# Reordering a fused adaLN + linear attention + MLP + MoE layer: the MLP slot of the steady step, the first step, and the order of units in the last MoE phase

## The edit

Steady step: the first LayerNorm of m is cut in two, `m_u` (subtract the mean, times 1 + ca), which now waits for the mean and not for `rstd`, and `m_h(m, q)`, one q ahead of the MoE unit in slot 6 and one behind it. In slot 5 VectorE makes `u2T_h` and `u2T_l` of q = 0 ahead of `c_hidden`, and TensorE starts the first two MLP products with their `u2T_h` parts (`a_f1_pair`). GpSimd runs `inv_std("x1")` ahead of `c_lo` and `inv_std("x")` ahead of `p_hb`. ScalarE's half of `a_norm2` moves from slot 4 to slot 5. `a_gate` waits for each half of `h2T` by itself. VectorE computes `x1` of the last tile ahead of the state sum.

First step: ScalarE copies the modulation rows out of PSUM, `m_u` and `m_h` on VectorE replace normalise on ScalarE and VectorE and the scale and shift on GpSimd for m = 0 and 2, the keys' ELU comes ahead of the queries', and `rest_of_setup`, `p_hb`, `p_norm` and the transposes of `y2` change places.

Last MoE phase (step 7): in its second half the shared unit comes first and goes to a bank of psR, and the low half of the last unit's `hid` is made by VectorE. The index functions `unit` and `shared_bank` replace `n // ALLU, n % ALLU` and psC throughout.

```diff
...
+def unit(c, n):
+    if c == LAST and n >= ALLU:
+        return 1, (n - ALLU - 1) % ALLU
+    return n // ALLU, n % ALLU
+def shared_bank(c, q):
+    return psR[:, q, :] if c == LAST else psC[:, :]
 def wide(row, n=TILES):
...
+    def a_f1(s, i):
         q, j = i // FC, i % FC
         if j == 0:
             pe.wait_ge(u2hi, 2 * s + q + 1)
             pe.wait_ge(u2lo, 2 * s + q + 1)
-        if c is not None and i == 0:
-            pe.wait_ge(silu_done, 2 * ALLU * c + MLP_SLOT)
-        if c is not None and i == 1:
-            pe.wait_ge(gu_ready, 2 * UNITS * c + MLP_SLOT)
-        if i >= 2:
-            pe.wait_ge(gelu_done, 2 * FC * s + i - 1)
+        pe.wait_ge(gelu_done, 2 * FC * s + i - 1)
         product((psA, psB)[i % 2][:, :], f1_h[:, j, :], f1_l[:, j, :], u2T_h[:, q, :],
                 u2T_l[:, q, :]).then_inc(f1_ps, 1)
+    def a_f1_pair(c, s):
+        pe.wait_ge(u2hi, 2 * s + 1)
+        for j, bank in enumerate((psA, psB)):
+            if c is not None and j == 0:
+                pe.wait_ge(silu_done, 2 * ALLU * c + MLP_SLOT)
+            if c is not None and j == 1:
+                pe.wait_ge(gu_ready, 2 * UNITS * c + MLP_SLOT)
+            pe.matmul(bank[:, :], f1_h[:, j, :], u2T_h[:, 0, :], start=True, stop=False)
+            pe.matmul(bank[:, :], f1_l[:, j, :], u2T_h[:, 0, :], start=False, stop=False)
+        pe.wait_ge(u2lo, 2 * s + 1)
+        for j, bank in enumerate((psA, psB)):
+            pe.matmul(bank[:, :], f1_h[:, j, :], u2T_l[:, 0, :], start=False, stop=True).then_inc(f1_ps, 1)
     def a_f2(s, i):
...
-            pe.wait_ge(hid_ready, 2 * ALLU * c + n)
-            product(psC[:, :], w1_h[:, uu, :], w1_l[:, uu, :], h2_h[:, q, :], h2_l[:, q, :]).then_inc(w1_ps, 1)
+            if c != LAST:
+                pe.wait_ge(hid_ready, 2 * ALLU * c + n)
+            product(shared_bank(c, q), w1_h[:, uu, :], w1_l[:, uu, :], h2_h[:, q, :], h2_l[:, q, :]).then_inc(w1_ps, 1)
             return
...
                         c_comb(c, n)
                     if i >= 2:
                         a_f2(s, i - 2)
+                    if c is None and i == 2 * FC - 1:
...
+                if c is not None:
+                    a_y2T(s, 0)
+                else:
                     p_transpose(p, 0)
-                    p_transpose(p, 1)
                 a_y2T(s, 1)
                 if c is None:
+                    p_transpose(p, 1)
                     p_qk(p, 0)
...
+        for i in range(first, last):
+            b = row_order[i]
+            act.wait_ge(s_modr_ps, i + 1)
+            act.activation(modr[:, :, b, :], banks[b][:, 0:3 * D].rearrange("p (r d) -> p r d", r=3),
+                           ACT.Copy).then_inc(s_modr_cp, 1)
...
-    m_norm(0, 0)
     tables_of(ACT.Exp)
+    modulation_copies(0, NSEQ)
     p_norm(0, 0)
     for q in range(2):
...
-                if c is None:
-                    act.wait_ge(s_weights, 3)
                 for i in range(2 * FC):
                     a_gelu(s, i)
                     if i == 1 and c is not None:
                         c_hi(c, n - 1)
-                    if i == 2 and c is None:
-                        p_norm(p, 0)
-                    if i == 5 and c is None:
-                        m_norm(m, 0)
-                    if i == 6:
+                    if i == (6 if c is not None else 5):
                         a_y2(s, 0)
                 if c is not None:
...
     def m_scale(m, q):
-        pool.wait_ge(u_ready, 2 * m + q if m else 1)
+        pool.wait_ge(u_ready, 2 * m + q)
         pool.tensor_tensor(u[:, q, :, :], u[:, q, :, :], modrow(ROW_CA, m, q), ALU.mult).then_inc(u_scaled, 1)
     def m_shift(m, q):
-        pool.wait_ge(u_scaled, 2 * m + q if m else 1)
+        pool.wait_ge(u_scaled, 2 * (m - 1) + q + 1)
         pool.tensor_tensor(h[:, q, :, :], u[:, q, :, :], modrow(ROW_SA, m, q), ALU.add).then_inc(h_ready, 1)
...
-    pool.wait_ge(s_modr, 1)
-    m_scale(0, 0)
-    m_shift(0, 0)
...
         for n in range(2 * ALLU + 2):
-            if c is not None and 1 <= n <= 2 * ALLU:
-                c_lo(c, n - 1)
             if s is not None and n == 4:
                 inv_std("x1", s)
+            if c is not None and 1 <= n <= 2 * ALLU - (c == LAST):
+                c_lo(c, n - 1)
+            if m is not None and n == MLP_SLOT and c is not None:
+                inv_std("x", m)
             if p is not None and n == MLP_SLOT and c is not None:
                 p_hb(s, p, 0)
                 p_hb(s, p, 1)
-            if m is not None and n == MLP_SLOT and c is not None:
-                inv_std("x", m)
             if s is not None and n == MLP_SLOT:
                 if c is None:
                     pool.wait_ge(u2_ready, 1)
                     for k in range(2, len(SPLITS)):
                         split_lo(k)
                     pool.wait_ge(s_wlo, len(SPLITS))
-                    inv_std("h", 1)
-                    inv_std("x", m)
+                    p_hb(s, p, 0)
+                    p_hb(s, p, 1)
                 if s in (0, 2):
                     pool.wait_ge(s_modr, NSEQ // 2 + (2 if s else 1))
                 a_gate_x1(s, 0)
                 a_mix(s, 0)
                 a_gate_x1(s, 1)
                 a_mix(s, 1)
-            if c is None and n == MLP_SLOT:
-                p_hb(s, p, 0)
-                p_hb(s, p, 1)
-            if c is None and n == 7:
-                m_scale(m, 0)
-                m_shift(m, 0)
-                m_scale(m, 1)
+                if c is None:
+                    inv_std("h", 1)
+                    inv_std("x", m)
             if s is not None and n == 9:
                 inv_std("X", s)
-            if c is None and n == 11:
-                m_shift(m, 1)
...
-    def m_h(m):
-        dve.wait_ge(rstd_done["x"], m + 1)
+    def m_u(m):
+        dve.wait_ge(mv_done["x"], m + 1)
         for q in range(2):
             for t in range(TILES):
                 k = q * TILES + t
                 last = dve.scalar_tensor_tensor(out=u[:, q, t, :], in0=xa[:, q, t, :], scalar=mv["x"][:, k, 0:1],
                                                 in1=modr[:, ROW_CA, seq(m, q), :], op0=ALU.subtract, op1=ALU.mult)
-            last.then_inc(u_ready, 1)
-        dve.wait_ge(hb_ready, 2 * m)
-        for q in range(2):
-            dve.wait_ge(u_ready, 2 * m + q + 1 - 1)
-            for t in range(TILES):
-                k = q * TILES + t
-                last = dve.scalar_tensor_tensor(out=h[:, q, t, :], in0=u[:, q, t, :], scalar=rstd["x"][:, k:k + 1],
-                                                in1=modr[:, ROW_SA, seq(m, q), :], op0=ALU.mult, op1=ALU.add)
-            last.then_inc(h_ready, 1)
-    def p_stats(p, q, halves=None):
-        dve.wait_ge(h_ready, halves or 2 * p + q + 1)
+            if m or q:
+                last.then_inc(u_ready, 1)
+    def m_h(m, q):
+        dve.wait_ge(rstd_done["x"], m + 1)
+        if m:
+            dve.wait_ge(hb_ready, 2 * m)
+        dve.wait_ge(u_ready, 2 * m + q if m else 1)
+        for t in range(TILES):
+            k = q * TILES + t
+            last = dve.scalar_tensor_tensor(out=h[:, q, t, :], in0=u[:, q, t, :], scalar=rstd["x"][:, k:k + 1],
+                                            in1=modr[:, ROW_SA, seq(m, q), :], op0=ALU.mult, op1=ALU.add)
+        last.then_inc(h_ready, 1)
...
                           wide(vb_row[:, :]), ALU.add).then_inc(v_ready, 1)
+    def p_elu_half(q, k):
+        dve.wait_ge(qk_relu, q + 1)
+        own, rows = slice(F * q, F * q + F), slice(F * k, F * k + F)
+        dve.scalar_tensor_tensor(out=(qT, kT)[k][own, :], in0=eqk[q][rows, :], scalar=1.0, in1=rqk[rows, q, :],
+                                 op0=ALU.min, op1=ALU.add).then_inc(kT_ready if k else qT_ready, 1)
...
-        dve.tensor_tensor(state[:, :], state[:, :], kv, ALU.add).then_inc(state_sum, 1)
+        if t < TILES - 1:
+            dve.tensor_tensor(state[:, :], state[:, :], kv, ALU.add).then_inc(state_sum, 1)
         dve.tensor_scalar(den[:, t % 2, :], nums[:, :, D], ATTN_EPS, None, ALU.add).then_inc(den_ready, 1)
         dve.wait_ge(den_ready, n)
         dve.reciprocal(rden[:, t % 2, :], den[:, t % 2, :]).then_inc(rden_ready, 1)
                                             in1=hb[:, q, t, :], op0=ALU.mult, op1=ALU.add)
         last.then_inc(x1_ready, 1)
         if t == TILES - 1:
+            dve.tensor_tensor(state[:, :], state[:, :], kv, ALU.add).then_inc(state_sum, 1)
             dve.wait_ge(state_sum, n)
...
+    def c_lo(c, n):
+        dve.wait_ge(hid_hi, 2 * ALLU * c + n + 1)
+        dve.tensor_tensor(hid_l[:, n % 3, :], hid[:, n % 3, :], hid_h[:, n % 3, :].bitcast(F32),
+                          ALU.subtract).then_inc(hid_lo_last, 1)
...
-            b = row_order[i]
-            dve.wait_ge(s_modr_ps, i + 1)
-            dve.tensor_copy(modr[:, :, b, :], banks[b][:, 0:3 * D].rearrange("p (r d) -> p r d", r=3)).then_inc(s_modr_cp, 1)
         dve.wait_ge(s_modr_cp, 2 * pair + 2)
```

(116 more changed lines are left out.)

16 lines of the change are left out of this document (3 added, 13 removed).

## What the kernel has to compute

```python
x = L0_attn_x                                  # (8 sequences, 1024, 128) fp32
mod = (_silu(c) @ wmod).reshape(8, 6, 1, -1)   # sa, ca, ga, sb, cb, gb; |ga|, |gb| clamped to >= 0.25
h = _layernorm(x) * (1 + ca) + sa
x = x + ga * _L0_attn_ref(h, ...)
h = _layernorm(x) * (1 + cb) + sb
x = x + gb * _L0_ffn_ref(h, ...)

def _L0_attn_ref(x, ...):                      # D = 128, F = 64
    x_norm = _layer_norm(x, ln1_w, ln1_b)
    Q = elu(_linear(x_norm, q_w, q_b)) + 1.0
    K = elu(_linear(x_norm, k_w, k_b)) + 1.0
    V = _linear(x_norm, v_w, v_b)
    x = x + _linear(_causal_linear_attn(Q, K, V), o_w, o_b)
    h = _layer_norm(x, ln2_w, ln2_b)
    return x + _linear(gelu(_linear(h, f1_w, f1_b)), f2_w, f2_b)   # hidden 512

def _L0_ffn_ref(x, ...):                       # 16 experts of 64, top 4 within the best 2 of 4 groups
    y = einsum('tei,edi,te->td', silu(x @ w1) * (x @ w3), w2, comb)
    return y + silu(x @ ws1.T) * (x @ ws3.T) @ ws2.T               # + shared expert
```

## Where the time went without the edit

| | |
|---|---|
| median of 3 runs | 719.08 us (717.61 to 720.57) |
| profiled execution: its time / span | 719.62 us / 717.3 us |
| busy in the span | PE 638.9 us (89%), DVE 543.5 (76%), ACT 377.0 (53%), POOL 360.6 (50%) |
| PE busy and granted clock, 0 to 54 us | 34.65 us, 0.71 |
| PE busy and granted clock, 77 to 96 us | 15.11 us, 0.59 |
| PE busy and granted clock, 285 to 315 us (MLP slot of one step) | 26.07 us, 1.00 |
| PE busy and granted clock, 315 to 357 us (rest of that step) | 39.94 us, 1.00 |
| PE busy and granted clock, 700 to 717.3 us | 9.94 us, 0.84 |

### Profiler output for the unedited kernel

How to read it: one execution, slowest core, us unless ns; L and a number is a source line. 1 busy time by engine, 2 the same in 40 slices (tenths; PEclk the granted TensorE clock), 3 DMA queues, 4 the chain that set the end, 5 groups by cost and what they waited for, 6 DMA issues and landing times.

```text
span 717.3 us, 9351 instructions
## 1 busy us (share of the span) xinstructions
PE 638.9 (89%) x2952; PEld 452.0 (63%) x2952; DVE 543.5 (76%) x1635; ACT 377.0 (53%) x645; POOL 360.6 (50%) x358
## 2 busy tenths in 40 slices
PE   5769699889998999889998999989999998998995
PEld 3546566566766667566665667556666665676674
DVE  7866677799768988789877998689863987178553
ACT  2537546454565554663565544754566543563553
POOL 3488334645464454645445555644445544354553
PEclk9659789999999999999999999999999999899998
DMA  8020200000300012000300003000200001000100
GB/s 245 12 58 10 80 1 0 1 0 16 104 0 1 15 45 60 0 1 15 104 0 1 15 10 95 0 1 15 74 1 1 15 28 48 0 1 15 45 15 16
DMA packets 29648, 20.92 MB, mean 29 GB/s; under 512 B 2144, under 2 KB 27680, under 8 KB 29600
## 3 DMA queue, kind: packets, MB, share of 16 engines
q1 hardware_dynamic: 29600, 20.33, 9.2%
HBM read 11.93 MB, written 4.19 MB: 22 GB/s over the span
## 4 chain that ended last, share of the span: by engine, by line
PE 39%; DVE 27%; POOL 14%; issue 12%; ACT 5%; POOLq 0%; DVEq 0%; ACTq 0%
PE psAB L320 5%; PE psAB L322 4%; PE psAB L321 4%; POOL hid_l L870 4%; DVE u L985 4%; POOL rstd_x L830 3%; DVE gu L1160 3%; DVE hid L1169 3%; PE psR L420 3%; PE psCY L320 3%; PE psCY L507 2%; POOL hb L851 2%; DVE un L965 2%; PE psCY L321 2%; PE psCY L322 2%
## 5 line engine op out<-in xcount | busy, mean ns | idle before, releaser
L870 POOL TENSOR_TENSOR hid_l<-hid,hid_h 128x512 fp32r<-128x512 f32 x144 | 187.2, 1300 | 276.6 <-ACT hid_h L728 276.0
L1160 DVE TENSOR_TENSOR gu<-psAB,g 128x512 f32<-128x512 f32 x128 | 87.8, 686 | 66.8 <-ACT g L721 55.3
L728 ACT ACTIVATE hid_h<-hid 128x512 fp32r<-128x512 f32 x144 | 90.4, 628 | 81.0 <-DVE hid L1169 73.4
L721 ACT ACTIVATE g<-psAB 128x512 f32<-128x512 f32 x128 | 75.7, 592 | 102.6 <-PE psAB L322 101.5
L320 PE MATMUL psAB<-h_h,w_h 128*128 128x512 f32 x256 | 113.9, 445 | 12.6 <-DVE gu L1160 12.6
L322 PE MATMUL psAB<-h_l,w_h 128*128 128x512 f32 x256 | 102.3, 400 | 0.0
L321 PE MATMUL psAB<-h_h,w_l 128*128 128x512 f32 x256 | 101.8, 398 | 0.0
L1169 DVE TENSOR_TENSOR hid<-psCY,gu 128x512 f32<-128x512 f32 x128 | 87.7, 685 | 8.8 <-PE psCY L507 6.4
L320 PEld LDWEIGHTS psAB<-h_h,w_h 128*128 128x128 f32 x256 | 48.7, 190 | 36.2 <-DVE gu L1160 19.3
L320 PE MATMUL psCY<-hid_h,w_h 128*128 128x512 f32 x144 | 61.3, 426 | 9.2 <-POOL hid_l L870 8.4
L507 PE MATMUL psCY<-combT,sel 128*128 128x512 f32 x128 | 58.6, 458 | 7.0 <-DVE hid L1169 4.8
(11 more groups left out here) (222 smaller groups left out, 1255.3 us busy)
## 6 DMA issues: line engine op xcount, KB each, us to landing
xa<-in_x SPq DMA_DIRECT2D x16, 256.0 KB, 3.7
xb<-in_x SPq DMA_DIRECT2D x16, 256.0 KB, 4.2
Xo<-X SPq DMA_DIRECT2D x8, 512.0 KB, 3.4
out<-o SPq DMA_DIRECT2D x16, 256.0 KB, 2.3
X<-in_w1T SPq DMA_DIRECT2D x1, 512.0 KB, 5.0
Xo<-in_w3T SPq DMA_DIRECT2D x1, 512.0 KB, 5.8
gu<-in_w2T SPq DMA_DIRECT2D x1, 512.0 KB, 6.1
y<-in_sel SPq DMA_DIRECT2D x1, 512.0 KB, 5.8
```

The source lines that it names most:

```text
L721: act.activation(g[:, n % 2, :], psA[:, :], ACT.Silu).then_inc(silu_done, 1)
L728: act.activation(hid_h[rows, n % 3, :], hid[rows, n % 3, :], ACT.Copy).then_inc(hid_hi, 1)
L870: pool.tensor_tensor(hid_l[:, n % 3, :], hid[:, n % 3, :], hid_h[:, n % 3, :].bitcast(F32), ALU.subtract).then_inc(hid_lo, 1)
L1160: dve.tensor_tensor(gu[:, n % 2, :], psB[:, :], g[:, n % 2, :], ALU.mult).then_inc(gu_ready, 1)
```

## A guess before measuring

TensorE was taken to bound the steady step (busy 89%). Terms: 19 us there, 3.7 and 2.5 in first step and setup, 3 at the end, sum 28, VectorE perhaps giving 1 or 2 back: 692 us, range 681 to 704.

## Timing with the edit

Change in run time: -2.5%.

| | before | changed |
|---|---|---|
| median | 719.34 us (717.61 to 720.57, 4 runs) | 701.13 us (701.03 to 701.49, 4 runs) |
| ratio, 95% interval | | 0.9751 (0.9733 to 0.9770) |
| profiled execution: time / span | 719.62 / 717.3 us | 701.07 / 699.3 us |

What follows compares the result with a forecast made beforehand.

Steps and rivals of the forecast that it cites:

- LayerNorm part: Steady MLP slot: `u` starting at the mean removes TensorE's wait for `gu` in five steps, about 11 of 12.6 us.
- The prediction's rival: Steady step: `u` stays at 6.44 us, VectorE becomes limit, seven steps lose 1 us each: 726 us; slower given 0.04.
- u2T part: Steady step: TensorE's `u2T_h` wait, 10.1 us in seven steps, shrinks by 8 us.
- First step: GpSimd's scale and shift leave the chain, 3.7 us; fused `h` and keys first save about 2.5 us of setup.
- The end: Last MoE phase: shared unit first and VectorE's subtraction cut 3.96 us before the last w2 product to about 0.8: 3 saved.

## Afterwards

### Why the whole gain came from the steady step, and the first step and the end gave none

**The outcome and its cause.** The change takes the kernel from 719.34 to 701.13 us (ratio 0.9751, 0.9733 to 0.9770), because TensorE no longer waits for `gu` and `u2T_h` of VectorE around the MLP slot of the steady step. With the reordering of the steady step alone, and the first step and the last MoE phase as before, the kernel took 700.18 us (ratio 0.9728, 0.9710 to 0.9747): that is all of it. The forecast was 692 us, 27 us less; 18.2 came. It lies inside the stated range of 681 to 704, but of its terms (11 and 8 us in the steady step, 3.7 and 2.5 in the first step, 3 at the end) the last three brought nothing that the times show.

**LayerNorm part: right.** The prediction said that `u` waits 5.21 us for `rstd_x` and holds back `gu` of unit 6, for which TensorE waits 2.15 us, and took 11 us for the five steps. With this part alone the kernel was 10.6 us faster (ratio 0.9853, 0.9824 to 0.9883). In one step of 81.68 us TensorE's waits for `gu` went from 2.5 to 0.3 us and the step to 79.18. What the prediction did not see is that eight `u` operations, 6.44 us before, take 2.23 us now. They had stood beside four 128x512 operations of GpSimd (`xg`), of which these are the first and the last in the kernel before, and stand now beside its power of 8 elements:

```profile
297.60 1.38 POOL L855 TENSOR_TENSOR xg<-x,modr 128x512 f32<-128x512 f32 x1
301.72 1.27 POOL L861 TENSOR_TENSOR xg<-xg,xb 128x512 f32<-128x512 f32 x1
```

The stall has not gone away; it moved to the first four operations of `h`, which take 5.31 us (1.1 us fewer than `u` did), and since only four of them are left ahead of `gu`, TensorE's product there starts without a wait in its row. The prediction's rival, that `u` stays at 6.44 us and VectorE becomes the limit (726 us), fell on this. Whether the swap on GpSimd (`inv_std` ahead of `p_hb`), the earlier `u` or the halved `h` would have been enough alone was not run.

**u2T part: the mechanism right, the size off.** The prediction took 8 of the 10.1 us that TensorE waited for `u2T_h`. The wait went whole, and with this part alone the kernel was 5.2 us faster (ratio 0.9927, 0.9901 to 0.9953). Two things took the rest. In a step with a LayerNorm block the waits fell by only 0.7 us, from 5.5 to 4.8: `un`, one link ahead in the same chain, was waited for 0.9 us in place of 0.4, and `gu` 2.7 in place of 2.5. And in three of four such steps the granted clock fell to 0.50 (1.2 GHz) for about 3.5 us behind the wait of 2.4 us for `gu` that was still there: 82.0 to 82.1 us a step in place of the 81.00 of the one without a fall. The prediction priced no clock. The kernel before had one such fall in these four steps, 1.2 us, the changed kernel none.

**Both parts together** brought 19.6 us (0.9728), where the prediction had 19. That the two meet is in part luck: the u2T term was too large, and the clock, which it left out, came on top. The two parts alone add up to 15.8 us with an uncertainty of about 3. In a step with a LayerNorm block at a granted clock of 1.00 they add without helping each other: 2.50 and 0.68 us alone, 3.14 us together.

**First step: wrong.** The prediction took 3.7 us for GpSimd's scale and shift that leave the chain, and 2.5 us for setup. The setup did get shorter, by 1.2 us (`un` of the first step starts at 47.78 us in place of 48.95), but the first combT, ScalarE's copy that closes the first step's routing, came at 91.91 us in place of 91.51. The work that left GpSimd and ScalarE went to VectorE: the chain of the changed kernel goes through VectorE from 50 to 73 us with no gap over 0.5 us, and VectorE is busy 22.23 of the 23 us from 54 to 77 (14.22 before). Two places in its order were tried. `rest_of_setup`, now ahead of the statistics, takes 8.6 us there (52.76 to 61.34), 3.8 us before, because its small operations are held by GpSimd's large ones; with it put behind the statistics the kernel took 697.09 us (ratio 0.9685, 0.9661 to 0.9708) and the first combT came at 88.47 us. `h` of m = 2, now ahead of the routing, holds `score` back by 1.45 us; with it behind the routing the kernel took 700.49 us, a difference that the times do not resolve. The step of the prediction that failed is that work leaving the chain on one engine was counted as time, without asking what the engine that takes it over was doing. By the second combT the changed kernel is 0.6 us ahead of the one with the steady step alone (175.86 and 176.50 us), which is all that the traces leave for the first step.

**The end: wrong.** The prediction took 3 us, because the last w2 product comes sooner behind the last expert unit. It does: from that unit's `hid` to the end it is 8.12 us in place of 11.76. But the shared unit did not vanish, it moved ahead of the expert units of its half, beside the other shared unit, and the stretch before got 4.20 us longer. From the last combT to the end it is 53.03 us against 53.09, and with the old order put back into the changed kernel 53.06. The failed step is the same: only the place that gets shorter was priced. An estimate from the trace of before: a shared unit is six matmuls 0.23 us apart, 1.4 us of TensorE that only change their place, about half of the term. Of the 4.20 us, 2.1 are idle time of TensorE around the two neighbouring shared units.

**What holds VectorE's operations back.** VectorE's operations of 0.17 us that take 1.2 us, and its `h` at 1.3 us a piece in place of 0.27 (2.18 for eight), end with GpSimd's operation or within 0.15 us of it. The Trainium skill, "SBUF — State Buffer", section "SBUF: two separate sides", says that VectorE and GpSimd lock a shared pair of ports: "whichever of {DVE op in a 2-port perf mode, or with two SBUF inputs (only against a GpSimd op that reads SBUF); GpSimd op} starts first gets the pair for the whole instruction". For the 128x512 operations this trace agrees that the one held back waits to the other's end (between 52 and 60 us of the changed kernel, each small one that began behind one took 1.1 to 1.2 us). Where the two begin together it does not decide: at 56.43 us VectorE's operation began 0.02 us ahead of GpSimd's and took its 0.17 us, at 292.20 us one of `h` began 0.02 us ahead of `xg` and took 1.44 us. For the 1.73 us power of 8 elements the lock for the whole instruction does not hold: an operation with two SBUF inputs took 0.17 us in the midst of it. No run took a large GpSimd operation away on its own, so the ports as the cause rest on this agreement and on the durations.

### What to carry to other kernels

Price a reordering at both ends: what leaves one place of an in-order engine arrives at another, and a total over the whole stretch (here from one combT to the next, or to the end) shows whether the two cancel. Removing a wait brings its length only if the next link of its chain is not close behind; 1.5 us of waiting was worth 0.7. Compare steps at the same granted clock before saying what a part is worth: here a fall of the clock behind a wait that was left cost 1.0 to 1.2 us a step. Where VectorE operations have durations far over their usual, look at what GpSimd runs beside them, and move them to where it runs small operations or none.

### What the runs showed of the hardware that was not expected

- Eight 128x128 operations of VectorE with two SBUF inputs took 2.2 us alone or beside a power of 8 elements on GpSimd, and 6.44 us beside four 128x512 operations of GpSimd of 1.3 us each. The order of the two engines' programs sets which it is.
- Behind the same wait of TensorE of 2.2 to 2.4 us the granted clock fell to 0.50 (1.2 GHz) for about 3.5 us in some steps and stayed at 1.00 in others: from the second combT to the sixth once in four steps of the kernel before, and three times in four with the u2T part alone. A step with the fall took 1.0 to 1.2 us more.
- The same small VectorE operation took 0.17 us or 1.2 us, and the trace shows the longer one as busy, not idle. So the changed kernel's VectorE share, 80%, holds time in which VectorE by all signs waited.
